# Attention with a switch feed-forward on eight cores: the order of roundings, small loads and bias rows in the opening stage

## The edit

The first evacuation of AM stands behind 13 feeds instead of 15, the first of W2 behind 34 instead of 35, and the second behind 39 instead of 42; two more feeds are placed behind it. The rows U and WC are made in banks 5, 6 and 7 instead of 0, 1 and 2. The load of `bout_t` waits for feed 27 instead of 30. The four small loads (`ctrl` 256 KB, `ident` 32 KB, `fbias` 16 KB, `glmask` 4 KB) move from there to behind feed 61.

```diff
-    feed_to(15)
+    feed_to(13)
     am_done = evacuate(list(product(AM, wq, wk, 0, 0)))
     feed_to(23)
     am_done += evacuate(list(product(AM, wq, wk, 0, 1)))
     feed_to(27)
-    T.wait(t_bcb, bank_free[0], bank_free[1], bank_free[2])
+    T.wait(t_bcb, bank_free[5], bank_free[6], bank_free[7])
...
-            t_u = mm(bank(0)[:, m:m + 1], wk(d)[:, m * 128:(m + 1) * 128], BCB[:, d:d + 1],
+            t_u = mm(bank(5)[:, m:m + 1], wk(d)[:, m * 128:(m + 1) * 128], BCB[:, d:d + 1],
...
-            t_wc = mm(bank(1 + h), BCB[:, 8 + d:9 + d].broadcast_to([128, 128]),
+            t_wc = mm(bank(6 + h), BCB[:, 8 + d:9 + d].broadcast_to([128, 128]),
...
-    t_ub = ve(copy, UB[:], bank(0)[:, 0:8])
+    t_ub = ve(copy, UB[:], bank(5)[:, 0:8])
     VE.wait(t_wc)
-    t_wcs = ve(copy, WC[:], PS[:, 512:3 * 512])
-    bank_free[0], bank_free[1], bank_free[2] = t_ub, t_wcs, t_wcs
-    feed_to(35)
-    GP.wait(fed[30])
+    t_wcs = ve(copy, WC[:], PS[:, 3072:4096])
+    bank_free[5], bank_free[6], bank_free[7] = t_ub, t_wcs, t_wcs
+    feed_to(34)
+    GP.wait(fed[27])
     d_bo = dma(GP, "bo", BO, bout_d)
-    d_cb = dma(GP, "cb", CB[:], ctrl_d)
-    d_id = dma(GP, "id", IDT[:], ident_d)
-    d_fb = dma(GP, "fb", FBT[:], fbias_d)
-    d_gl = dma(GP, "gl", GLM[:], glmask_d)
     w2_done = evacuate(list(product(W2, wv, wo, 16, 0)))
-    feed_to(42)
+    feed_to(39)
     w2_done += evacuate(list(product(W2, wv, wo, 16, 1)))
+    feed_to(41)
...
-            feed_to(min(42 + 2 * (t + 1), 64))
+            feed_to(min(41 + 2 * (t + 1), 64))
...
     for t in range(NT - 2):
         values(t, lambda h: (t * 2 + h + 2) % 8)
+
+    GP.wait(fed[61])
+    d_cb = dma(GP, "cb", CB[:], ctrl_d)
+    d_id = dma(GP, "id", IDT[:], ident_d)
+    d_fb = dma(GP, "fb", FBT[:], fbias_d)
+    d_gl = dma(GP, "gl", GLM[:], glmask_d)
```

## The program it belongs to

```python
x = L0_attn_x                                   # [8, 4096, 1024] f32
qkv = x @ W_qkv + b_qkv;  q, k, v = split(qkv)
attn = softmax(q @ k.T / 32);  x = layernorm(x + (attn @ v) @ W_out + b_out)
# feed-forward: groups of 16 tokens, 16 x 4 experts of width 64
logits = einsum('...btd,des->...btes', grouped, controller) + tie
perm = (logits == max(logits, axis=-3))         # one token per group and expert
inner = relu(einsum('...besd,desf->...besf', sel(perm), f1) + bias)
x = layernorm(x + scatter(einsum('...besf,esfd->...besd', inner, f2), perm))
```

## Baseline

| | |
|---|---|
| median of 3 runs | 1552.4 us (1550.98 to 1783.94) |
| the profiled execution's own time | 1553.21 us |
| its span, slowest core | 1551.6 us (cores 1545.1 to 1551.6) |
| PE busy | 1432.7 us (92%) |
| DVE, ACT, POOL busy | 769.3 (50%), 487.7 (31%), 159.6 us (10%) |
| chain that ended last | PE 81%, DMA 6%, ACT 5% |

### One profiled run, no edit

One profiled execution on the slowest core, in us unless ns is written; L12 is line 12 of the kernel. 1 busy time (PEld: TensorE's weight loads), 2 busy tenths in 40 slices (PEclk: granted clock), 3 DMA queues, 4 the chain that ended last, 5 costly groups with the idle time before them and its releaser, 6 DMA issues.

```text
span 1551.6 us, 24544 instructions; the slowest of 8 cores (1545.1 to 1551.6 us)
## 1 busy us (share of the span) xinstructions
PE 1432.7 (92%) x8720; PEld 675.4 (44%) x8720; DVE 769.3 (50%) x1476; ACT 487.7 (31%) x825; POOL 159.6 (10%) x205
## 2 busy tenths in 40 slices
PE   5989999999999999999999999999999889967772
PEld 2434444444444444444444444444444467722220
DVE  2344424435434543552552454345355456698883
ACT  3330022122221222122212122212221267689883
POOL 0000000000000000000000000000010042005553
PEclk9999999999999999999999999999999899966765
DMA  9982005434744472543453456344134675304444
GB/s 282 297 260 97 1 16 89 81 63 89 115 83 76 82 119 52 101 82 75 89 109 75 79 100 108 68 85 86 29 88 80 160 247 162 124 28 156 154 155 150
DMA packets 222807, 170.30 MB, mean 110 GB/s; under 512 B 175296, under 2 KB 190288, under 8 KB 221664
## 3 DMA queue, kind: packets, MB, share of 16 engines
q1 hardware_dynamic: 214416, 132.75, 36.1%
q0 software_dynamic: 8128, 35.98, 10.5%
q10 hardware_dynamic: 144, 0.01, 0.0%
HBM read 118.62 MB, written 41.94 MB: 103 GB/s over the span
## 4 chain that ended last, share of the span: by engine, by line
PE 81%; DMA 6%; ACT 5%; issue 3%; DVE 2%; POOL 2%; SPq 0%; DVEq 0%; ACTq 0%; POOLq 0%
PE ps L128 81%; ACT arenaA L137 4%; DMA vw<-xt 2%; DMA vw<-wo 2%; DMA vw<-wkt 1%; DVE arenaA L142 1%; POOL arenaA L844 1%; DMA xT<-hsp 1%; DVE bnbuf L148 1%; DVE small L143 0%; POOL y L124 0%; SPq L124 0%; DMA arenaA<-hsp 0%; DMA arenaA<-arenaA 0%; DVE arenaA L144 0%
## 5 line engine op out<-in xcount | busy, mean ns | idle before, releaser
L128 PE MATMUL ps<-xT,arenaA 128*128 128x512 bf16 x2560 | 564.2, 379 | 7.9 <-ACT arenaA L137 7.9
L128 PE MATMUL ps<-vw,arenaA 128*128 128x512 bf16 (+1 forms) x3072 | 518.0, 369 | 38.3 <-ACT arenaA L137 17.4
L128 PEld LDWEIGHTS ps<-xT,arenaA 128*128 128x128 bf16 x2560 | 247.4, 98 | 301.3 <-issue 11.8
L128 PEld LDWEIGHTS ps<-vw,arenaA 128*128 128x128 bf16 (+1 forms) x3072 | 225.2, 106 | 319.1 <-issue 77.3
L137 ACT ACTIVATE arenaA<-ps,small 128x1024 bf16<-128x1024 f32 x128 | 141.4, 1110 | 519.1 <-DVE small L144 519.1
L146 DVE TENSOR_REDUCE small<-ps 128x1 f32<-128x512 f32 x256 | 175.7, 687 | 244.3 <-PE ps L128 244.1
L137 ACT ACTIVATE arenaA<-ps 128x512 bf16<-128x512 f32 (+2 forms) x303 | 209.1, 762 | 61.1 <-PE ps L128 59.0
L128 PE MATMUL ps<-arenaA,xT 128*128 128x128 bf16 (+1 forms) x1536 | 191.3, 276 | 12.7 <-ACT arenaA L137 8.0
L145 DVE SCALAR_TENSOR_TENSOR arenaA<-ps,small,arenaA 128x1024 f32<-128x1024 f32 x64 | 82.2, 1284 | 186.7 <-PE ps L134 139.0
L128 PEld LDWEIGHTS ps<-arenaA,xT 128*128 128x128 bf16 x1536 | 111.8, 99 | 91.8 <-issue 26.5
L142 DVE CAST arenaA<-ps 128x512 bf16<-128x512 f32 (+1 forms) x145 | 105.9, 762 | 45.8 <-PE ps L128 45.2
(11 more groups left out here) (65 smaller groups left out, 606.8 us busy)
## 6 DMA issues: line engine op xcount, KB each, us to landing
vw<-xt SPq DMA_DIRECT2D x32, 512.0 KB, 9.5
arenaA<-x SPq DMA_DIRECT2D x32, 512.0 KB, 6.9
f1b<-f POOLq DMA_DIRECT2D x32, 256.0 KB, 5.8
hsp<-arenaA POOLq DMA_DIRECT2D x32, 256.0 KB, 3.8
f2b<-f POOLq DMA_DIRECT2D x32, 256.0 KB, 5.5
arenaA<-f1b SPq DMA_DIRECT2D x32, 256.0 KB, 3.7
vw<-f2b SPq DMA_DIRECT2D x8, 1024.0 KB, 6.1
y<-arenaA POOLq DMA_DIRECT2D x32, 256.0 KB, 3.2
```

The source lines that it names most:

```text
L128: fn = lambda e, o=out, l=lhsT, r=rhs, a=first, z=last, k=kw: e.matmul(o, l, r, start=a, stop=z, **k)
```

## Timing with the edit

Run time stayed within half a per cent, down by 0.23%.

The changed kernel took 1549.4 us (median of 16 runs), the kernel before 1552.6 us beside it. The ratio is 0.9977, 95% interval 0.9969 to 0.9985: 3.6 us less, and clear of zero. In some executions of these kernels the cores of a die show a lower granted clock and take longer: the ratio leaves these out (the medians of the rest are 1552.4 and 1548.7 us), and the profile of the changed kernel, in which cores 6 and 7 were so (0.936 and 0.938), is read on core 5, the core that the rows of before come from, and on cores 0 to 5 where a mean is given.

A forecast was written before the change was run, and what follows sets the result against it. Everything behind the opening was taken as bound by PE and shifting with it: 1.3 + 4.2 + 1.7 = 7.2 us gained, less perhaps 1 us for other cores, gives 1546 us, with 1542.5 to 1551 holding it 8 times in 10.

The forecast's parts named there:

- The pause that the forecast rested on: Ahead of the CO bias rows: PE's 4.17 us wait for ScalarE's evacuation behind feed 41 goes, with 39 feeds ahead.
- The step that failed: the rows U and WC: First bias rows need banks 5 to 7, evacuated last: start moves from 49.75 to near 50.4 us; 1.04 us WC wait goes.
- 1.7 us of slow clock: Behind the 4.17 us pause, 16 bias matmuls took 5.30 us where 16 took 3.61 before; counted as 1.7 us gained.
- the 7.2 us that the prediction added up: Opening stage, up to the end of the bias rows: 1.3 + 4.2 + 1.7 us gained, ending near 87.5 instead of 94.7.
- The second W2 half, forecast to end 1.3 us earlier: Opening stage on PE: the second W2 product ends near 84.0 us, 1.3 us earlier; the first half 0.7 us earlier.
- the other waits that went: Opening stage: waits of 0.60 us before the first W2 evacuation's matmuls, 1.40 us at AM and 1.04 us for WC go.
- The gain between the AM halves: First AM half's evacuation no longer stands behind the fifteenth feed; the 1.40 us wait before 35.25 us goes.
- The 1 us that the prediction took off for the other cores: Whole kernel: perhaps 1 us less gain, as other cores' transfers may be later than this one's.
- The feared loss: Staging slots free up to 2.5 us later, transfers fall behind, feed 39 arrives near 92 us, clock falls: 1553 us.

## Looking back

### Why the prediction was right, and its sum too large

The forecast was 1546 us, 6.4 us faster, with a range of 1542.5 to 1551. Measured were 1549.4 us and a ratio of 0.9977 (0.9969 to 0.9985), 3.6 us. The pause that the forecast rested on was there and went; the size was a good half of what was forecast.

**The main cause.** Before, ScalarE could not evacuate the second W2 half until it had rounded feed 41, and that feed came late (on core 5 it was rounded at 87.75 us). PE stood 1.45 to 4.25 us ahead of the CO rows (mean of eight cores 3.2), and on five of eight cores the granted clock was low after it, so that 16 matmuls took 5.30 instead of 3.61 us (1.1 us on average). Together that is 4.3 us; the start of the values products moved from 92.78 to 88.62 us, by 4.2 us, and the rest of the span stayed at 1456 us. The prediction had said that with 39 feeds instead of 42 ahead of it this evacuation would no longer wait. This step was right in mechanism, and the edit alone (39 instead of 42 feeds ahead of that evacuation) gave 0.9980, as much as the whole change.

**What the prediction missed: two cures for one pause.** It gave the whole pause to the order of roundings and nothing to the moved loads. With the loads moved and all 42 feeds still ahead, the pause went too, and the kernel took 0.9972 (0.9959 to 0.9984) of the time before; with both undone and the rest of the change in place it took 1.001 (0.9999 to 1.002). Four loads of 308 KB together and the first f1 copy, which the same wait holds back, took 3.8 us of all sixteen DMA engines between 58 and 90 us, and without them feed 41 was rounded at 82.88 instead of 87.75 us on core 5, before PE was done (on the mean of the cores at 81.0 instead of 86.6). The two gains don't add: the edit of the order takes feed 41 out of the evacuation's way, the moved loads let it land before the evacuation is due. The pause would have gone for either reason, and the prediction knew of one. The Trainium skill, in "DMA: Bandwidth & Descriptors", section "Queues, rings and completion order", says that each engine takes turns between the queues it has work for, packet by packet. The trace agrees as far as it goes: both queues were served in the same 32 us, the feeds' with 81.1% of the engines' time beside the other's 16.1%, and with 89.5% beside 4.3%; the order of the packets it doesn't show.

**The step that failed: the rows U and WC.** The prediction had the U rows start near 50.4 us on core 5 (50.65 measured) and the products behind them 0.7 us earlier. That left out the clock. It reckoned 1.7 us of slow clock behind the wait of 4.17 us ahead of the CO rows, and none behind the wait of some 2 us that it itself put ahead of the U rows. The trace before had a nearer case on the same core:

```profile
28.55 5.30 PE L128 MATMUL ps<-vw 128*128 128x512 bf16 x16 [2.15 <-ACT vw L137]
```

These 16 matmuls took 5.30 us behind a wait of 2.15, with a granted clock of 0.59 between 28 and 32 us. The wait ahead of the U rows was 2.62 us on core 5 (1.33 to 5.01 us on cores 0 to 5), the granted clock behind it was 0.50 between 52 and 55 us, which is 1.2 GHz of 2.4, and the 16 WC matmuls took 5.91 instead of 3.61 us. The Trainium skill, in "TensorE: Matmul & The Clock Gate", section "What's actually happening", has PE run at 1.2 GHz when it has been idle; the trace agrees on the level, with 0.50. Not every wait was followed by it: on core 1 before, PE stood 3.63 us ahead of the CO rows and their 16 matmuls took 3.61 us. The term left out is 2.3 us, and it closes the sum on this core: the 7.2 us that the prediction added up less 2.3 is 4.9 us, and the values products started 5.0 us earlier. The second W2 half, forecast to end 1.3 us earlier (near 84.0), ended 0.9 us later (at 86.2 instead of 85.3). Over cores 0 to 5 the term is 1.9 us on average, and with it nothing is left of the other waits that went: the gain of the cores' mean is that of the one pause.

**The gain between the AM halves was moved, not made.** The first AM evacuation behind 13 feeds ended the 1.40 us wait, as forecast, and the second evacuation then stood behind feed 22, which was rounded at 47.23 us before and at 47.31 after. PE was early, and waited there: the U rows started at 49.61 us on the mean of cores 0 to 5, where they had started at 49.95. With that evacuation put ahead of feeds 21 and 22, the wait fell from 3.7 to 1.9 us on average and the values products started 1.1 us earlier; the time, 0.9971 (0.996 to 0.9982), can't be told from that of the change. With the rows back in banks 0, 1 and 2 and feed 22 still ahead it was 0.9977, so the banks alone aren't the cause.

**The wrong core for the mean.** The sum was made on core 5, the one whose values products started last before (94.58 us against a mean of 92.78) and whose pause was among the longest (4.17 us against 3.2). It gained 5.0 us there; the cores together gained 4.2. The end is set by the slowest of eight, and which core that is changes from run to run, so the mean was the better measure. The 1 us that the prediction took off for the other cores was about this; that the time fell by 3.6 us and the mean of the starts by 4.2 is within the 1 us or so by which single executions differ.

**What did not happen.** The feared loss was that staging slots come free later and feed 39 arrives near 92 us. The transfers did stand still (on core 5 the DMA share was 0.00 between 87 and 90 us, where it was 0.81 before), but what PE needed next had landed: on core 5 after the change feeds 39, 41, 43 and 45 were rounded back to back from 87.05 us on, before the products that need feed 39 started at 89.61, and no core waited ahead of the values products.

**Left open.** How the 0.9986 of the change without the W2 edit and the 0.9972 of the moved loads alone differ can't be told: the intervals overlap, and in both the values products start within 0.2 us of each other. Nor was it tried how much of the 3.8 us belongs to the four loads and how much to the f1 copy, nor the U and WC rows in the first banks together with 21 feeds.

### What to carry to other kernels

Where an engine both rounds inputs and evacuates banks in one order, ask of each evacuation which transfer it stands behind, and what else shares the DMA engines with that transfer: a small load that is not needed yet can be what a matmul waits for. Two edits that cure one wait don't add up, so undo each of them alone, and both, before giving either the credit. Price every wait of TensorE that an edit adds with the slow clock that may follow it (here 1.3 to 2.9 us on most cores, nothing on some), and work the sum out on all cores, not on the one that the page shows.

### What the runs showed of the hardware that was not expected

The length of a wait did not decide whether a slow stretch followed. With the second AM evacuation behind 21 feeds, cores 4 and 5 waited 1.33 us, ran the 64 one-column matmuls of the U rows, and then took 5.30 and 5.08 us for the 16 WC matmuls; on core 7, after the same wait, they took 3.61 us. In the kernel before, core 1 waited 3.63 us and its 16 CO matmuls took 3.61 us, while core 3 waited 3.14 us and its took 5.30. What else decides it was not tried. The queue of small loads was dearer than its bytes: 0.58 MB took 3.8 us of all engines, while 1.29 MB more of feeds fitted into 8.4% of 32 us, 2.7 us. Part of the 0.58 MB is written as bf16 and read as f32, twice the bytes; which of the loads was the dear one was not told apart.
